# The last stage of a fused graph kernel: its second aggregation and its third weights in two-part single precision

**Profile.** How to read it: one execution, slowest core, us unless ns; L and a number is a source line. 1 busy time by engine, 2 the same in 40 slices (tenths; PEclk the granted TensorE clock), 3 DMA queues, 4 the chain that set the end, 5 groups by cost and what they waited for, 6 DMA issues and landing times. The chain is left out here.

```text
span 799.2 us, 12375 instructions
## 1 busy us (share of the span) xinstructions
PE 745.6 (93%) x4589; PEld 635.2 (79%) x4589; DVE 532.8 (67%) x1384; ACT 463.2 (58%) x819; POOL 209.4 (26%) x262
## 2 busy tenths in 40 slices
PE   6999999999999999996967998999799999999995
PEld 6899978899998878653426776888799999999894
DVE  3899766767777698998576887798334443434344
ACT  1766677667766657785856776356644444344441
POOL 3344422121110052861004774133101001010101
PEclk9999999999999999999886999999999999999998
DMA  5211080000000000000000000000000000000001
GB/s 166 89 60 59 14 239 2 0 1 1 1 1 1 1 0 2 1 0 1 0 0 1 2 1 1 1 2 0 2 1 14 14 27 14 27 14 27 14 27 40
DMA packets 16779, 17.40 MB, mean 22 GB/s; under 512 B 1616, under 2 KB 11472, under 8 KB 16720
## 3 DMA queue, kind: packets, MB, share of 16 engines
q1 hardware_dynamic: 16720, 16.61, 7.0%
HBM read 12.41 MB, written 4.19 MB: 21 GB/s over the span
## 5 line engine op out<-in xcount | busy, mean ns | idle before, releaser
L758 ACT ACTIVATE gates<-ps,lbias 128x512 f32<-128x512 f32 (+1 forms) x252 | 147.7, 637 | 14.7 <-PE ps L112 11.2
L368 POOL TENSOR_TENSOR H<-hf,H 128x512 fp32r<-128x512 f32 (+1 forms) x36 | 50.1, 1393 | 177.8 <-DVE H L538 177.8
L110 PE MATMUL ps<-H,lstm 128*128 128x512 f32 (+1 forms) x252 | 94.3, 374 | 0.5 <-ACT gates L758 0.5
L1585 ACT ACTIVATE f_h<-ps 128x512 f32<-128x512 f32 x96 | 57.5, 599 | 64.0 <-PE ps L112 61.0
L112 PE MATMUL ps<-H,lstm 128*128 128x512 f32 (+1 forms) x252 | 92.7, 368 | 0.0
L111 PE MATMUL ps<-H,lstm 128*128 128x512 f32 (+1 forms) x252 | 92.6, 368 | 0.0
L749 ACT ACTIVATE tanc<-cell 128x512 f32<-128x512 f32 (+1 forms) x72 | 41.9, 582 | 67.8 <-DVE cell L601 56.7
L131 DVE TENSOR_TENSOR f_a<-ps,f_a 128x512 fp32r<-128x512 f32 x32 | 22.1, 692 | 84.1 <-ACT f_a L124 84.1
L532 DVE TENSOR_TENSOR hf<-gates,tanc 128x512 f32<-128x512 f32 (+1 forms) x72 | 47.7, 663 | 38.5 <-ACT tanc L749 28.5
L1548 PE MATMUL ps<-whole,f_h 128*128 128x128 f32 x512 | 59.9, 275 | 0.7 <-ACT f_h L1585 0.7
L1548 PEld LDWEIGHTS ps<-whole,f_h 128*128 128x128 f32 x512 | 58.5, 192 | 1.1 <-ACT f_h L1585 1.1
(11 more groups left out here) (230 smaller groups left out, 1866.2 us busy)
## 6 DMA issues: line engine op xcount, KB each, us to landing
fc<-in_xt SPq DMA_DIRECT2D x16, 256.0 KB, 2.7
out<-f_res SPq DMA_DIRECT2D x32, 128.0 KB, 1.9
lraw<-in_lstm_w SPq DMA_DIRECT2D x8, 256.0 KB, 2.9
late_raw<-in_late_w SPq DMA_DIRECT2D x8, 96.0 KB, 3.1
whole<-in_whole_w SPq DMA_DIRECT2D x1, 576.0 KB, 3.7
gnn<-in_gnn_w SPq DMA_DIRECT2D x1, 192.0 KB, 2.4
row_i<-in_src SPq DMA_DIRECT2D x1, 128.0 KB, 3.2
bg0b<-in_bg SPq DMA_DIRECT2D x1, 64.0 KB, 3.0
```

Of the source, the lines that this page charges most:

```text
L110: nc.tensor.matmul(out, wh, xh, start=start, stop=False)
L368: nc.gpsimd.tensor_tensor(lo_, cols(c, hf[:, c.q, 0:c.n]), f32(hi_), ALU.subtract).then_inc(H_done, 1)
L758: nc.scalar.activation(gates[:, c.q, g, 0:c.n], ps[:, 4 * c.q + g, 0:c.n], ACT.Tanh if g == 2 else ACT.Sigmoid, bias=m.lbias[:, col:col + ...
L1585: nc.scalar.activation(BUF[s][:, k, :], ps[:, BANK[s][k], :], ACT.Relu).then_inc(hi[s], 1)
```

**Timings so far.**

| what | value |
|---|---|
| time, median of 3 runs | 801.12 us (800.83 to 802.17) |
| the profiled execution's own time | 800.9 us |
| its span | 799.2 us |
| busy over the span | PE 745.6 us, DVE 532.8 us, ACT 463.2 us |
| PE busy, 620 to 640 us and 700 to 720 us | 20.00 of 20.00 us |
| DVE and ACT busy, 700 to 720 us | 6.83 and 9.71 of 20.00 us |
| granted TensorE clock in both | 1.00 |
| first work of the last stage, last matmul of it | 563.3 us, 791.8 us |

**Task.**

```python
def _L3_gnn_ref(x, adj, S, W1, W2, W3):          # called with S = adj
    def _slconv(x, adj, S, W):
        support = jnp.einsum('bnf,fh->bnh', x, W)
        weighting = adj * S
        return jnp.einsum('nm,bmh->bnh', weighting, support)
    h = jax.nn.relu(_slconv(x, adj, S, W1))      # 128 -> 256
    h = jax.nn.relu(_slconv(h, adj, S, W2))      # 256 -> 512
    return _slconv(h, adj, S, W3)                # 512 -> 128

x = _layernorm(x + _L3_gnn_ref(x, adj, adj, L3_gnn_W1, L3_gnn_W2, L3_gnn_W3), axis=-1)
```

**Patch.** Product 2 becomes three `fp32r` matmuls (`mm3`) for each plain one, h1 now in two parts and the adjacency's two parts moving, 128 columns each. In product 4 the weights are made stationary in two parts (`w3`, split once by VectorE in the stage before) and h2, now in two parts, moves with 512 columns. Its result comes out with the features on the partitions, so ScalarE copies it to `t3`, and a new product 5 transposes it in four blocks. The low parts of h1 and h2 are new work for VectorE. h2 moves to the memory of an earlier tile, V, and "last" moves behind product 1.

```diff
+                    if i == SPLIT:
+                        w = whole(m, "L3W3", 0, 4 * 128)
+                        nc.vector.tensor_copy(w3[:, HI, :], w).then_inc(split, 1)
+                        v.wait_ge(split, 1)
+                        nc.vector.tensor_tensor(w3[:, LO, :], w, f32(w3[:, HI, :]), ALU.subtract).then_inc(split, 1)
...
-    BEHIND = (0, 0, 0, 1, 1)
-    PARTS = (1, 2, 2, 4, 1)
+    BEHIND = (0, 0, 0, 1, 1, 2)
+    PARTS = (1, 2, 2, 4, 1, 1)
...
-    BANK = ((0,), (1, 2), (3, 1), (4, 5, 6, 7), (5,))
+    WHOLE_F32 = (False, False, False, False, True, False)
+    BANK = ((0,), (1, 2), (3, 1), (4, 5, 6, 7), (5,), (3,))
...
-    ORDER = [(0, 0), (3, 0), LAST, (3, 1), (1, 0), (1, 1), (3, 2), (3, 3), (2, 0), (2, 1), NEXT, (4, 0)]
+    ORDER = [(0, 0), (3, 0), (5, 0), (3, 1), (1, 0), (1, 1), LAST, (3, 2), (3, 3), (2, 0), (2, 1), NEXT, (4, 0)]
     DEPTH = 3
-    BUF = (ax, h1, a1, h2, s3)
+    BUF = (ax, h1, a1, h2, t3, s3)
...
         elif s == 2:
             for b, ob in enumerate(group4(o)):
                 c = slice((b % 2) * 256 + k * 128, (b % 2) * 256 + (k + 1) * 128)
-                last = nc.tensor.matmul(ob, h1[:, b // 2, c], m.adj2[:, :], start=True, stop=True)
+                last = mm3(nc, ob, h1[:, HI, b // 2, c], h1[:, LO, b // 2, c], m.adj2s[:, HI, :], m.adj2s[:, LO, :],
+                           True, True)
...
+        elif s == 4:
+            for t in range(4):
+                c = slice(t * 128, (t + 1) * 128)
+                last = mm3(nc, o, w3[:, HI, c], w3[:, LO, c], h2[:, HI, t, :], h2[:, LO, t, :], t == 0, t == 3)
         else:
-            for b, ob in enumerate(group4(o)):
-                c = slice(b * 128, (b + 1) * 128)
-                for t in range(4):
-                    last = nc.tensor.matmul(ob, h2[:, t, c], whole(m, "L3W3", t), start=t == 0, stop=t == 3)
+            for ob, x in zip(group4(o), group4(t3)):
+                last = nc.tensor.transpose(ob, x, m.ident[:, :])
```

More of the change, by code:

```diff
@@ L1122, in sem @@
             return ctx.enter_context(nc.semaphore(name))
+        over_V = -(-nc.sbuf_base // 32) * 32
         V = sb("V", [128, 2, NG, GB, D], F32R)
@@ L1161, in l2_l3 @@
         SOFT = (NG // 2 + 6, NG + 6)
-        l3_tensor, l3_scalar, l3_vector, l3_gpsimd, l3_sync, L3_DEPTH = l3(nc, m, ctx, out, added2)
+        w3, l3_tensor, l3_scalar, l3_vector, l3_gpsimd, l3_sync, L3_DEPTH = l3(nc, m, ctx, over_V, out, added2)
         L3 = FIRST + NG + 2
+        SPLIT = FIRST + NG // 2 + 6
+        split = sem("f_split")
         SLOTS = L3 + NG + L3_DEPTH
@@ L1478, in over_pre2, with l3 @@
     return made
-def l3(nc, m, ctx, out, out_read):
+def l3(nc, m, ctx, over_V, out, out_read):
     def sb(name, shape, dt=F32):
@@ L1488, in sem @@
         return ctx.enter_context(nc.semaphore(name))
-    ax, h1, a1, h2, s3, res = over_pre2(nc, [
-        ("f_ax", [128, 2, GN], F32R), ("f_h1", [128, 2, GN], F32), ("f_a1", [128, 2, 2, GN], F32R),
-        ("f_h2", [128, 4, GN], F32), ("f_s3", [128, 2, GN], F32R), ("f_res", [128, 2, GN], F32)])
+    ax, h1, a1, s3, res, w3 = over_pre2(nc, [
+        ("f_ax", [128, 2, GN], F32R), ("f_h1", [128, 2, 2, GN], F32R), ("f_a1", [128, 2, 2, GN], F32R),
+        ("f_s3", [128, 2, GN], F32R), ("f_res", [128, 2, GN], F32),
+        ("f_w3", [128, 2, 4 * 128], F32R)])
+    h2 = nc.alloc_sbuf_tensor_at("f_h2", [128, 2, 4, GN], F32R, offset=over_V)
+    t3 = nc.alloc_sbuf_tensor_at("f_t3", [128, GN], F32, offset=over_V + 4 * 2 * 4 * GN)
     stats = sb("f_stats", [128, B, 6])
@@ L1500, in l3, with single @@
         "last", "added", "counted", "gathered", "guarded", "ready", "written", "made")]
-    prod, hi, lo = [[sem(f"f_{n}{s}") for s in range(5)] for n in ("prod", "hi", "lo")]
+    prod, hi, lo = [[sem(f"f_{n}{s}") for s in range(6)] for n in ("prod", "hi", "lo")]
     stored = [sem(f"f_stored{u}") for u in range(2)]
-    BEHIND = (0, 0, 0, 1, 1)
-    PARTS = (1, 2, 2, 4, 1)
-    RELU = (False, True, False, True, False)
-    BANK = ((0,), (1, 2), (3, 1), (4, 5, 6, 7), (5,))
+    BEHIND = (0, 0, 0, 1, 1, 2)
+    PARTS = (1, 2, 2, 4, 1, 1)
+    RELU = (False, True, False, True, False, False)
+    WHOLE_F32 = (False, False, False, False, True, False)
+    BANK = ((0,), (1, 2), (3, 1), (4, 5, 6, 7), (5,), (3,))
     LAST_BANK = 3
     LAST, NEXT = "last", "next"
-    ORDER = [(0, 0), (3, 0), LAST, (3, 1), (1, 0), (1, 1), (3, 2), (3, 3), (2, 0), (2, 1), NEXT, (4, 0)]
+    ORDER = [(0, 0), (3, 0), (5, 0), (3, 1), (1, 0), (1, 1), LAST, (3, 2), (3, 3), (2, 0), (2, 1), NEXT, (4, 0)]
     DEPTH = 3
-    BUF = (ax, h1, a1, h2, s3)
+    BUF = (ax, h1, a1, h2, t3, s3)
+    def single(s, k):
+        return BUF[s][:, k, :] if PARTS[s] > 1 else BUF[s][:, :]
     def pair(s, part):
@@ L1556, in tensor @@
                 if live(i, 2):
-                    pe.wait_ge(lo[4], i - 1)
+                    pe.wait_ge(lo[5], i - 1)
                     mm3(nc, ps[:, LAST_BANK, :], m.adj2s[:, HI, :], m.adj2s[:, LO, :], s3[:, HI, :], s3[:, LO, :],
@@ L1567, in tensor @@
             elif k == 0:
-                pe.wait_ge((hi if RELU[s - 1] else lo)[s - 1], count(s - 1, PARTS[s - 1] - 1, g))
+                pe.wait_ge((hi if WHOLE_F32[s - 1] else lo)[s - 1], count(s - 1, PARTS[s - 1] - 1, g))
             if (s, k) == (2, 0):
@@ L1583, in scalar @@
             act.wait_ge(prod[s], count(s, k, i - BEHIND[s]))
-            if RELU[s]:
-                nc.scalar.activation(BUF[s][:, k, :], ps[:, BANK[s][k], :], ACT.Relu).then_inc(hi[s], 1)
+            func = ACT.Relu if RELU[s] else ACT.Copy
+            if WHOLE_F32[s]:
+                nc.scalar.activation(single(s, k), ps[:, BANK[s][k], :], func).then_inc(hi[s], 1)
             else:
-                take_hi(nc, pair(s, k)[HI], ps[:, BANK[s][k], :]).then_inc(hi[s], 1)
+                take_hi(nc, pair(s, k)[HI], ps[:, BANK[s][k], :], func).then_inc(hi[s], 1)
     def vector(v, i):
@@ L1606, in vector @@
                     gather_rows(nc, v, mv, stats, i - 2, counted, gathered)
-            elif live(i, BEHIND[what[0]]) and not RELU[what[0]]:
+            elif live(i, BEHIND[what[0]]) and not WHOLE_F32[what[0]]:
                 s, k = what
@@ L1610, in vector @@
                 h_, l_ = pair(s, k)
-                take_lo(nc, l_, ps[:, BANK[s][k], :], h_).then_inc(lo[s], 1)
+                take_lo(nc, l_, ps[:, BANK[s][k], :], h_, relu=RELU[s]).then_inc(lo[s], 1)
     def gpsimd(pool, i):
@@ L1628, in sync @@
             sp.wait_ge(stored[u], 32 * NG // 2)
-    return tensor, scalar, vector, gpsimd, sync, DEPTH
+    return w3, tensor, scalar, vector, gpsimd, sync, DEPTH
 def kernel(**inputs):
```

**Estimate beforehand.** TensorE was taken to bound the last stage; 0.7 us more a group, 11 us for 16, with about 1 us at the end and 0.7 us at the start, gave 801 + 12 = 813 us, range 799 to 824.

**After the run.** New time over old: 1.016, so slower.

The changed kernel takes 814.16 us (median of 4 runs, 813.25 to 814.49); the kernel before took 801.02 us beside it. The ratio is 1.016, 95% interval 1.0145 to 1.0175: it is slower by 1.6%. The profiled execution has a span of 812.3 us against 799.2.

The account below looks back on a forecast made before the run.

Parts of the forecast that it names:

- What bounds the stage: Last stage: TensorE is the limit, so a group costs the sum of its matmul distances and new low parts hide.
- The price of a narrow `fp32r` matmul: Product 2: each matmul's weight load sets 0.112 us; 24 make 2.69 us, 0.90 us more a group.
- The way to the faster side: Product 2: loads go as fast as columns, 24 at 0.06 us; about 794 us; faster by over 0.2% given 0.17.
- The opposite risk: Product 2: short fp32r matmuls run at the plain rate, 0.22 us each, giving about 856 us; no chance of its own.
- Product 4: Last stage: 12 wide matmuls, 2.75 us, and four transposes, 0.53 us, in place of 3.57 us; 0.29 us saved.
- one more change between plain and `fp32r` work: In each group of the last stage: a switch between the two kinds of matmul costs about 0.1 us.
- The ends: Last stage: the start waits 0.7 us for h1's first low part; the end loses about 1 us net.
- The sum: Whole kernel: 16 groups add 11 us and with the ends 801 + 12 = 813 us; slower by over 0.2% given 0.77.

**Why the prediction was right, and which terms were off.**

**What bounds the stage.** The prediction took TensorE as the limit, so that a group costs the sum of its matmuls, with all new low parts hidden. That held within the groups: TensorE is busy for 20.00 of 20.00 us from 620 to 640 and from 700 to 720 us after the change, while VectorE rose from 6.83 to 11.98 us in the second of these windows.

**The price of a narrow `fp32r` matmul.** Product 2, the second aggregation (`s == 2` in the diff), turns each plain matmul of 128 moving columns, two records in the trace, into three `fp32r` ones. Their price was the open term, as no matmul of that shape was in the kernel before. The prediction read it from the slope of two weight loads, 108 ns for 32 columns and 188 for 128, and took 0.112 us, 2.69 us for the 24 of product 2. It measured 0.11 us and 2.63 us. This is the main cause of the slowdown: product 2 went from 16 records at 0.112 us (1.79 us) to 24 matmuls at 0.11 us (2.63 us), 0.84 us more in each of 16 groups, 13.4 us, and with 0.05 us more for the first matmul behind them 0.89 us, 14.2. Three passes cost no less each than the two records of a plain matmul, because each brings a load of 128 held columns. The runs show both parts of that. With product 2 put back to plain single precision and the rest of the change kept, the kernel took 798.18 us, 0.4% less than the kernel before (801.42 beside it); with product 2 changed alone it took 816.65 us, 15.2 more. With 64 moving columns instead of 128 in product 2 its matmuls stayed 0.11 us apart (815.24 us); with 64 held columns they stood 0.06 us apart, and the kernel took 796.23 us.

The Trainium skill, "TensorE: Matmul & The Clock Gate", section "LDWEIGHTS (loading the stationary operand)", has the time of a load as its number of columns over 1.2, in ns, whatever the number of partitions; an estimate from it is 107 ns for 128 and 53 for 64. The distances between the matmuls agree, with 0.11 us and 0.06 us; the records of the loads themselves last 194 and 136 ns and overlap.

The same page, section "Weight-path perf modes — Fast Weight Load (FWL) and DoubleRow", keeps the fast load for inputs that are not single precision. The `fp32r` loads here fit that, as they are no faster than plain ones: their mean is 194 ns in the changed product 2, and the median of the plain ones of product 4 before is 192.

**The way to the faster side.** The prediction gave it as loads that go as fast as the columns move, 0.06 us a matmul and about 794 us. The first pair of each product 2 does stand 0.06 us apart. The load for its first matmul starts during the last wide matmul, and the next one as soon as the first matmul starts. All later ones stand 0.11 us apart. TensorE's weight loads in the changed kernel, from the timeline:

```profile
711.23 0.19 PEld L110 LDWEIGHTS ps<-adj2s,f_h 128*128 128x128 f32 x1
711.46 0.19 PEld L111 LDWEIGHTS ps<-adj2s,f_h 128*128 128x128 f32 x1
711.57 0.19 PEld L112 LDWEIGHTS ps<-adj2s,f_h 128*128 128x128 f32 x1
711.68 0.19 PEld L110 LDWEIGHTS ps<-adj2s,f_h 128*128 128x128 f32 x1
```

From the second on the starts are 0.11 us apart, each 0.06 us ahead of its own matmul. With 64 held columns the kernel came to 796.23 us, near that figure: what kept it out of reach was the load of 128. The opposite risk, narrow matmuls at 0.22 us each and 856 us, did not come either.

**Product 4.** The product with W3 now holds the weights and moves h2, 512 columns wide, and its result is transposed back. Forecast: 12 wide matmuls at 0.23 us, 2.75 us, and four transposes, 0.53 us. Measured: 2.84 and 0.36 us. The first wide matmul takes 0.28 us because it follows the narrow ones. The transposes were priced too high by the way the rows were read. In both places four of them last 0.60 us from the first start to the last end, with starts 0.11 us apart; the 0.53 us were the distance to the next kind of work, which there started 0.20 us behind the last transpose and here 0.03. With the 0.08 us by which the next wide matmul is longer, four transposes cost 0.44 us, four records at 0.11. So that 0.08 us is part of them, and the forecast's 0.1 us for one more change between plain and `fp32r` work did not come as a cost of its own. A group grew by 0.55 to 0.58 us and not by 0.7, and 16 groups by about 9 us and not by 11: a term mis-sized by a fifth.

**The ends.** Forecast 1.7 us for both, measured about 4 in the profiled execution (13.4 us of the stage less 9.3 for 16 groups). This is the term that was too small. The low part of h1 lengthened TensorE's first wait for it from 0.69 to 1.41 us, as forecast; another wait of 0.5 us behind it vanished. What the sum did not have is the clock: 3.4 us at 0.50 near the first product 2, about 1.6 us, and again over the last product. There three wide matmuls stand 0.59 and 0.43 us apart and not 0.34 and 0.24 as before, and with the third some 0.7 us are lost. The end grew by 2.0 us and not by 1. Without the 2.3 us of the clock the ends come to about 1.8.

**The sum.** Its terms, 11 us for the groups and 1.7 for the ends, make 12.7; it was put down as 12, and unrounded (0.71 us a group) they make 13.1 and 814 us. The groups were 2 us too dear and the ends some 2.4 too cheap, which nearly cancel. That 813 us lies so near to 814.16 is in part luck; the limit and the price of the narrow matmul are not.

**What to carry to other kernels.**

The price of an `fp32r` matmul in a row of them is here the larger of two: the moving columns (0.45 ns each in the 512-column rows) and the load of the held ones (0.11 us for 128 of them, at most 0.06 for 64). In plain single precision the two can't be told apart at 128 columns, as a record of 512 moving columns costs 0.43 us, 0.84 ns a column, and by that 128 columns would ask for 0.11 us too (20 records in an earlier stage of the kernel before, at a granted clock of 1.00, the last of which starts some 8.1 us behind the first):

```profile
399.67 8.75 PE L1109 MATMUL ps<-c_hid,whole 128*128 128x512 f32 x20
```

Three `fp32r` passes pay where the moving side is well over 128 columns, as in product 4, 3.57 us to 2.84; with 128 held and 128 moving columns two plain records at 0.11 us beat three passes at 0.11 us. So make the wide operand the moving one, even where the result must then be transposed back (0.44 us here), and split a change into its halves before judging it: here one was worth −3 us and the other +15, and the half that gains, kept alone, made the faster kernel.

**What the runs showed of the hardware.**

- A matmul of 128 held columns costs 0.11 us with 64 or 128 moving columns in `fp32r`. Those with 256 moving columns (the product with W1) stand 0.115 us apart, so load and columns overlap whole.
- Behind a row of narrow `fp32r` matmuls the first matmul costs 0.05 us more (0.28 us for a wide one instead of 0.23; with product 2 changed alone, 3.62 us for the plain product 4 instead of 3.57). Behind a plain row the first wide one starts 0.03 us after the last record and takes 0.31, which is no loss in sum.
- The load follows TensorE's clock: at the granted clock of 0.50 the matmuls of product 2 stand 0.21 us apart.
- The Trainium skill, "TensorE: Matmul & The Clock Gate", section "Back-to-back issue gap", has about 81 ns for a sustained row of loads and matmuls with 128 moving columns. Here it is 0.11 us in `fp32r` and in plain single precision, and the measurement decides.
- The half-clock stretch near the first product 2 came in the profiles of the changed kernel and of that with 64 moving columns, and not in those of the kernel before and of the other three. It came after TensorE had been idle for 2.2 and 1.4 us; the kernel with product 2 changed alone had the same two waits at a clock of 1.00, so what decides is open.
